# Two graph attention layers and a masked attention layer over 64 graphs: weight preparation cut into pieces inside the software pipeline, and the layer norms' last step in three-operand form

### Which function is being tuned?

```python
h = jnp.maximum(_layernorm(x, axis=-1), 0.0)
x = x + gnn(adj, h, W1, att_src1, att_dst1, b1, W2, att_src2, att_dst2, b2)
h = jnp.maximum(_layernorm(x, axis=-1), 0.0)
x = x + attention(h, adj, Wq, Wk, Wv, Wo)

def gat_layer(x, mask, W, a_src, a_dst, bias, concat):
    xl = (x @ W).reshape(B, N, H, F)
    asrc = jnp.einsum('bnhf,hf->bnh', xl, a_src)
    adst = jnp.einsum('bnhf,hf->bnh', xl, a_dst)
    e = jax.nn.leaky_relu(asrc[:, :, None, :] + adst[:, None, :, :], 0.2)
    attn = jax.nn.softmax(jnp.where(mask[..., None], e, -1e9), axis=1)
    out = jnp.einsum('bsdh,bshf->bdhf', attn, xl)
    out = out.reshape(B, N, H * F) if concat else out.mean(axis=2)
    return out + bias

def gnn(adj, x, W1, att_src1, att_dst1, b1, W2, att_src2, att_dst2, b2):
    mask = (adj > 0) | jnp.eye(N, dtype=bool)[None]
    h = jax.nn.elu(gat_layer(x, mask, W1, att_src1, att_dst1, b1, concat=True))   # 4 heads of 128
    return gat_layer(h, mask, W2, att_src2, att_dst2, b2, concat=False)           # 1 head of 256

def attention(x, adj, Wq, Wk, Wv, Wo):                                           # 8 heads of 32
    q, k, v = heads(x @ Wq), heads(x @ Wk), heads(x @ Wv)
    scores = jnp.where(adj != 0, einsum('bhnd,bhmd->bhnm', q, k) / sqrt(32), -inf)
    out = einsum('bhnm,bhmd->bhnd', softmax(scores), v).reshape(b, n, d)
    return jax.nn.relu(out) @ Wo
```

### What does the change do?

Every piece of the preparation becomes a function of its own in the engines' lists, run for graph 0 alone (`once`), at the place and in the step that its lag gives. The order of the functions that were there, and their PSUM banks, stay. The scale chains and the column sums of W2 get room in banks 1, 4 and 3, with one-time waits (`after_once`) in the matmuls that write these banks later. W1 is loaded ahead of x, and the two attention vectors of layer 1 and b1 are loaded from ScalarE's queue with semaphores of their own; W1's largest value waits for W1 alone. The last step of both layer norms, (x - mean) * rstd, is a scalar_tensor_tensor whose third operand is rstd broadcast over the 256 columns, where it was a tensor_scalar with two per-partition scalars.

```diff
+def after_once(eng, sem, g, lag, value=1):
+
+    if 0 <= g.n + lag and g.n < LAGS:
+        eng.wait_ge(sem, value)
...
+        W2_SUMS = bank[:, 3]
+        PREP = {"w1": bank[:, 1], "proj": bank[:, 4]}
...
+        def once(function):
+
+            def first(g):
+                if g.n == 0:
+                    function(g)
+            return first
...
@@ SyncE and ScalarE: the first loads
-            for n in range(2):
-                sp.dma_start(x_in[:, n, :], x[n]).then_inc(x_here[n], 16)
             for k in range(KD):
                 sp.dma_start(w1[:, k, :, 0:HF // 2], W1[k * 128:(k + 1) * 128, :].rearrange("p (a c) -> p a c", a=2)).then_inc(s["w1_in"], 16)
-            for k in range(2):
-                sp.dma_start(att1[:, k, :], (att_src1, att_dst1)[k].rearrange("h f -> (h f)").partition_broadcast(128)).then_inc(s["w1_in"], 16)
-            sp.dma_start(b1_all[:, :], b1.partition_broadcast(128)).then_inc(s["w1_in"], 16)
-            sp.dma_start(x_in[:, 2, :], x[2]).then_inc(x_here[2], 16)
+            for n in range(3):
+                sp.dma_start(x_in[:, n, :], x[n]).then_inc(x_here[n], 16)
             sp.dma_start(adj_in[:, 0, :], adj[0]).then_inc(adj_here[0], 16)
...
@@ GpSimd
-                (e3_last_halves, 9), (masks, 3), (e3_first_halves, 8), (rsqrt1, 2), (rsqrt2, 6), (diagonal2, 5),
+                (e3_last_halves, 9), (split_low1, 6), (products_w2, 3), (masks, 3), (split_low2, 8), (split_low3, 9),
+                (picks, 0), (e3_first_halves, 8), (split_low0, 5), (products_w1, 1), (rsqrt1, 2), (rsqrt2, 6), (diagonal2, 5),
                 (normalise, 4),
-            ], graphs), before={3: lambda: (products_w1(), picks()), 4: products_w2, 5: lambda: (split_low(0), split_low(1)), 6: lambda: split_low(2), 7: lambda: split_low(3)})
...
@@ ScalarE
+            for k in range(2):
+                act.dma_start(att1[:, k, :], (att_src1, att_dst1)[k].rearrange("h f -> (h f)").partition_broadcast(128)).then_inc(s["att1_in"], 16)
+            act.dma_start(b1_all[:, :], b1.partition_broadcast(128)).then_inc(s["b1_in"], 16)
...
-                (v_copy, 9), (relu1, 3), (gat2_leaky, 6), (att_copy, 10), (abT_copy, 4), (gat1_copy, 5), (gat2_exp, 6),
-                (gat1_leaky, 4), (mha_exp_first, 8), (elu_exp, 5), (gat2_copy, 6), (mha_exp_last, 8), (qk_copy, 7),
-                (gat1_exp, 4), (relu2, 6),
-            ], graphs), before={5: lambda: (split_high(0), split_high(1)), 6: lambda: split_high(2), 7: lambda: split_high(3)})
+                (v_copy, 9), (split_high3, 9), (relu1, 3), (split_high2, 8), (gat2_leaky, 6), (att_copy, 10), (abT_copy, 4),
+                (gat1_copy, 5), (gat2_exp, 6), (gat1_leaky, 4), (mha_exp_first, 8), (elu_exp, 5), (gat2_copy, 6),
+                (mha_exp_last, 8), (qk_copy, 7), (split_high1, 5), (gat1_exp, 4), (split_high0, 4), (relu2, 6),
+            ], graphs))
...
@@ VectorE (the helper power_of_two and the functions that called it, as pieces)
+            def rows_of_largest(n, first, last):
+
+                rows, column = last - first, list(turned).index(n)
+                dve.wait_ge(turned[n], 1)
+                dve.tensor_reduce(row_largest[0:rows, column:column + 1], PREP[n][0:rows, 0:128], AX.X, ALU.max).then_inc(row_set[n], 1)
+                dve.wait_ge(row_set[n], 1)
+                dve.tensor_scalar(largest_diag[0:rows, first:last], ident[0:rows, 0:rows], row_largest[0:rows, column:column + 1], None,
+                                  ALU.mult).then_inc(diag_set[n], 1)
+
+            def powers_of_two(n, first, last):
+
+                dve.wait_ge(spread[n], 1)
+                dve.tensor_scalar(power[:, first:last], PREP[n][:, 128:128 + last - first], 2.0 ** -60, None, ALU.max).then_inc(power_set[n], 1)
+                dve.wait_ge(power_set[n], 1)
                 bits = power[:, first:last].bitcast(I32)
-                dve.tensor_scalar(bits, bits, 0x7f800000, None, ALU.bitwise_and).then_inc(s["power_set"], 1)
-                dve.wait_ge(s["power_set"], 2 * n + 2)
-                dve.tensor_scalar(scale[:, first:last].bitcast(I32), bits, -1.0, float(254 << 23), ALU.mult, ALU.add).then_inc(s["scale_set"], 1)
-
-            def prepare_w1():
-                dve.wait_ge(s["w1_in"], 16 * 5)
-                dve.wait_ge(s["ident_set"], 5)
-                dve.tensor_reduce(largest[:, 0:1], w1[:, :, :, high], AX.XYZ, ALU.max, apply_absolute_value=True).then_inc(s["largest_set"], 1)
+                dve.tensor_scalar(bits, bits, 0x7f800000, None, ALU.bitwise_and).then_inc(power_set[n], 1)
+                dve.wait_ge(power_set[n], 2)
+                dve.tensor_scalar(scale[:, first:last].bitcast(I32), bits, -1.0, float(254 << 23), ALU.mult, ALU.add).then_inc(scale_set[n], 1)
...
+            @once
+            def w1_largest(g):
+                dve.wait_ge(s["w1_in"], 16 * KD)
+                dve.tensor_reduce(largest[:, 0:1], w1[:, :, :, high], AX.XYZ, ALU.max, apply_absolute_value=True).then_inc(s["largest_w1"], 1)
...
+            @once
+            def w1_products(g):
+                dve.wait_ge(s["w1_in"], 16 * KD)
+                dve.wait_ge(s["att1_in"], 16 * 2)
                 for k in range(KD):
                     dve.tensor_tensor(prod[:, 2 * k, :].rearrange("p (a c) -> p a c", a=2), w1[:, k, :, high],
                                       att1[:, 0, :].rearrange("p (a c) -> p a c", a=2), ALU.mult).then_inc(s["w1_prod"], 1)
+
+            @once
+            def w1_sums(g):
...
+            @once
+            def w1_row(g):
+                dve.wait_ge(s["ident_set"], 5)
+                rows_of_largest("w1", 0, 2)
+
+            @once
+            def w1_scale(g):
+                powers_of_two("w1", 0, 2)
+                dve.wait_ge(scale_set["w1"], 1)
...
-            def prepare_w2():
+            @once
+            def proj_largest(g):
                 dve.wait_ge(s["proj_in"], 16 * 4)
                 dve.tensor_reduce(largest[:, 2:6], proj[:, :, :, :].rearrange("p k m n -> p m k n"), AX.XY, ALU.max,
-                                  apply_absolute_value=True).then_inc(s["largest_set"], 1)
-                dve.wait_ge(s["w2_prod"], 4)
-                for j in range(2):
-                    dve.tensor_reduce(w2[:, :, D + j:D + j + 1], prod2[:, 2 * j:2 * j + 2, :].rearrange("p b (a c) -> p b a c", a=2),
-                                      AX.X, ALU.add).then_inc(s["w2_set"], 1)
-                power_of_two(1, 2, 6)
+                                  apply_absolute_value=True).then_inc(s["largest_proj"], 1)
+
+            @once
+            def proj_row(g):
+                rows_of_largest("proj", 2, 6)
+
+            @once
+            def proj_scale(g):
+                powers_of_two("proj", 2, 6)
...
+            def w2_sums(g):
+                dve.wait_ge(s["w2_in"], 16 * 4)
+                dve.wait_ge(s["w2_prod"], 4)
+                for j in range(2):
+                    dve.tensor_reduce(w2[:, :, D + j:D + j + 1], prod2[:, 2 * j:2 * j + 2, :].rearrange("p b (a c) -> p b a c", a=2),
+                                      AX.X, ALU.add).then_inc(s["w2_set"], 1)
+
+            @once
+            def w2_shift(g):
 
                 dve.wait_ge(s["w2_in"], 16 * 4)
                 dve.wait_ge(s["w2_summed"], 1)
-                dve.tensor_tensor(b2_all[:, :], b2_all[:, :], X2[:, 0:D], ALU.subtract).then_inc(s["shift2_set"], 1)
-                dve.tensor_copy(shift2[:, :], X2[:, D:D + 2]).then_inc(s["shift2_set"], 1)
+                dve.tensor_tensor(b2_all[:, :], b2_all[:, :], W2_SUMS[:, 0:D], ALU.subtract).then_inc(s["shift2_set"], 1)
+                dve.tensor_copy(shift2[:, :], W2_SUMS[:, D:D + 2]).then_inc(s["shift2_set"], 1)
...
                 done(dve, s[rstd_set], g)
                 free(dve, s[free_sem], g)
-                dve.tensor_scalar(z[:, g.two, which, :], src, mv[:, g.two, which, 0:1], rstd[:, g.two, which:which + 1],
-                                  ALU.subtract, ALU.mult).then_inc(s[z_set], 1)
+                dve.scalar_tensor_tensor(out=z[:, g.two, which, :], in0=src, scalar=mv[:, g.two, which, 0:1],
+                                         in1=rstd[:, g.two, which:which + 1].to_broadcast((128, D)),
+                                         op0=ALU.subtract, op1=ALU.mult).then_inc(s[z_set], 1)
...
-                (xl2_evac, 6), (relu2_low, 7), (ab_high, 4), (v_low, 9), (ab_low, 4), (xl_evac, 4), (gat2_scores, 6),
-                (mha_max, 8), (att_low, 10), (relu1_low, 3), (residual2, 11), (norm1_moments, 2), (gat1_scores, 4), (elu, 5),
-                (gat2_recip, 6), (variance1, 2), (residual1, 6), (norm2_moments, 6), (variance2, 6), (qk_low, 7),
-                (ab2_evac, 5), (norm2_apply, 6), (gat1_recip, 4), (att_norm, 9), (norm1_apply, 2),
-            ], graphs), before={3: lambda: (prepare_w1(), prepare_b1()), 4: prepare_w2})
+                (xl2_evac, 6), (relu2_low, 7), (ab_high, 4), (v_low, 9), (ab_low, 4), (xl_evac, 4), (w1_row, 3),
```

(132 more changed lines are left out.)

25 lines of the change are left out of this document (16 added, 9 removed).

### What did one profiled run look like?

How to read it: one execution, slowest core, us unless ns; L and a number is a source line. 1 busy time by engine, 2 the same in 40 slices (tenths; PEclk the granted TensorE clock), 3 DMA queues, 4 the chain that set the end, 5 groups by cost and what they waited for, 6 DMA issues and landing times.

```text
span 772.6 us, 26496 instructions
## 1 busy us (share of the span) xinstructions
PE 716.3 (93%) x8398; PEld 593.4 (77%) x8398; DVE 681.4 (88%) x2017; ACT 591.6 (77%) x1865; POOL 515.8 (67%) x733
## 2 busy tenths in 40 slices
PE   0389999999999999999999999999999999999973
PEld 0157788888888888888888888888888888788852
DVE  4758899999999999999999999999999989999873
ACT  0167888888888778888888788788888888788752
POOL 5456777676767676667667766676677767766551
PEclk9999999999999999999999999999999999999996
DMA  6111555666578566557766656766655666655464
GB/s 197 33 37 43 106 112 112 121 110 118 118 117 115 116 112 113 119 114 115 122 110 118 112 124 115 115 110 120 114 119 116 113 119 106 112 118 105 89 110 89
DMA packets 270423, 84.70 MB, mean 110 GB/s; under 512 B 242896, under 2 KB 269904, under 8 KB 270288
## 3 DMA queue, kind: packets, MB, share of 16 engines
q1 hardware_dynamic: 270288, 83.02, 57.8%
HBM read 15.86 MB, written 8.39 MB: 31 GB/s over the span
## 4 chain that ended last, share of the span: by engine, by line
PE 75%; DVE 9%; DMA 5%; issue 4%; SPq 3%; ACT 1%; POOL 1%; DVEq 0%; ACTq 0%; POOLq 0%
PE bank L815 28%; PE bank L840 11%; PE bank L986 7%; PE bank L947 6%; DMA hT<-h_split 4%; PE bank L966 3%; PE bank L929 3%; PE bank L936 3%; PE bank L866 3%; PE bank L891 2%; PE bank L889 2%; PE bank L881 2%; SPq L276 1%; DVE top L756 1%; PE bank L874 1%
## 5 line engine op out<-in xcount | busy, mean ns | idle before, releaser
L497 ACT ACTIVATE e<-bank,nmx,q_power 128x128 f32<-128x128 f32 x512 | 194.7, 481 | 5.1 <-DVE nmx L761 5.1
L372 POOL CAST e_split<-e 128x512 f16<-128x512 f32 x128 | 82.4, 643 | 118.6 <-ACT e L497 118.6
L374 POOL TENSOR_TENSOR e_split<-e,e_split 128x512 f16<-128x512 f32 x128 | 151.7, 1185 | 10.3
L840 PE MATMUL bank<-w,h1T 128*128 128x258 f32 x512 | 122.8, 382 | 0.7 <-DVE shift L599 0.7
L386 POOL TENSOR_TENSOR rstd<-var,minus_half 128x1 f32<-128x1 f32 x128 | 71.7, 560 | 66.6 <-DVE var L625 66.6
L815 PE MATMUL bank<-w_split,hT 128*128 128x260 f16 x768 | 98.2, 278 | 12.3 <-DMA hT<-h_split 11.9
L840 PEld LDWEIGHTS bank<-w,h1T 128*128 128x128 f32 x512 | 96.6, 190 | 16.6 <-DVE h1T L655 1.6
L448 ACT ACTIVATE eT<-lr,nmx 128x128 f32<-128x128 f32 x256 | 102.7, 458 | 0.8 <-DVE nmx L713 0.8
L815 PE MATMUL bank<-h2T,proj_split 128*128 128x128 f16 x1536 | 97.4, 220 | 1.6 <-DMA h2T<-h_split 1.6
L815 PEld LDWEIGHTS bank<-h2T,proj_split 128*128 128x128 f16 x1536 | 92.0, 99 | 3.7 <-DMA h2T<-h_split 2.4
L815 PEld LDWEIGHTS bank<-w_split,hT 128*128 128x128 f16 x768 | 71.1, 98 | 24.5 <-issue 7.0
(11 more groups left out here) (116 smaller groups left out, 1921.7 us busy)
## 6 DMA issues: line engine op xcount, KB each, us to landing
x_in<-in_x_dram SPq DMA_DIRECT2D x64, 128.0 KB, 2.3
out_dram<-x_out SPq DMA_DIRECT2D x64, 128.0 KB, 2.0
adj_in<-in_adj_dram SPq DMA_DIRECT2D x64, 64.0 KB, 2.5
e3T<-e_split SPq DMA_TRANSPOSE x128, 3.1
hT<-h_split SPq DMA_TRANSPOSE x64, 2.4
h2T<-h_split SPq DMA_TRANSPOSE x64, 2.5
attT<-att_split SPq DMA_TRANSPOSE x64, 2.8
w<-in_L_gnn_W_dram SPq DMA_DIRECT2D x2, 256.0 KB, 3.1
```

The costliest lines, as they stand in the source:

```text
L372: pool.tensor_copy(e3_split[:, g.two, half, 0], e).then_inc(s[high_set], 1)
L374: pool.tensor_tensor(e3_split[:, g.two, half, 1], e, e3_split[:, g.two, half, 0], ALU.subtract).then_inc(s[low_set], 1)
L497: ins = act.activation(e3[:, g.two, h, :], S[:, h // 4, (h % 4) * N:(h % 4 + 1) * N], ACT.Exp, bias=nmx3[:, g.two, h:h + 1], scale=q_power ...
L840: ins = pe.matmul(X2[:, 0:D + 2], h1T[:, g.two, k * F:(k + 1) * F], w2[:, k, :], start=k == 0, stop=k == H - 1)
```

### How fast was the old version?

| | |
|---|---|
| median time | 775.59 us (773.32 to 776.01) |
| the profiled execution's own time | 774.69 us, with a span of 772.6 us |
| TensorE matmul (PE) | 716.3 us busy, 93% of the span |
| VectorE (DVE) | 681.4 us busy, 88% |
| ScalarE (ACT) | 591.6 us busy, 77% |
| GpSimd (POOL) | 515.8 us busy, 67% |
| granted TensorE clock, mean | 0.989 of full speed |
| chain of waits that ended last | PE 75%, DVE 9%, DMA 5%, issue 4%, the SyncE queue 3% |

### Faster or slower?

New time over old: 0.9894, so faster.

The changed kernel took 766.28 us (median of 5 runs, 763.73 to 768.98) where the kernel before took 775.52 us (773.32 to 776.01). The ratio is 0.9894, with a 95% interval from 0.9873 to 0.9914: 1.1% faster. The execution whose trace is read here is the slowest of the five (768.98 us, span 767.1 us), so the traces differ by 5.5 us of span where the medians differ by 9.2 us.

A forecast was written before the change was run, and what follows sets the result against it. It took a serial chain to bound the start and TensorE the full stretch, the tail staying: 775.6 - 7 - 1.5 = 767.1 us. It predicted 767 us, 761 to 772.5 us in 8 of 10 cases.

The forecast's parts named there:

- the filling of the pipeline: Kernel's start, one serial chain before graph 0 goes on: L663 from 33.74 to near 23 us, net about -7 us.
- the start: From first loads to L663: first project1 at 19.5 us, L663 10.7 us sooner, net about -7 us after later costs.
- the new norm form: Norms' last step, full stretch: VectorE gains about 0.5 us per graph, some 30 us in all; counted as -1.5 us.
- The two savings that it counted: Before the first project1: W1 and vectors about 3 us sooner; low half of h transposed before W1's splitting, another 3 us.
- The give-back: One and two steps after the start: W2 sums cost 2.35 us before a relu remainder, projections' scale chain about 1.5 us.
- TensorE sets the pace: Full stretch: TensorE is the limit, busy 596.30 of 600 us, so at most 3.7 us can be had there.
- the full stretch: The part behind the start, with TensorE busy 596.30 of 600 us; -1.5 us was counted there.

### Why was the prediction right?

It forecast 767 us and faster by over 0.5%; measured were 766.28 us and 1.1%. The main cause was the one named: the filling of the pipeline. Yet three terms were off, in both directions, and that the number was met to 1 us is luck: the start was worth about 11.4 us with the old norm form, where 7 us were counted, and the new norm form cost about 3 us, where a gain of 1.5 us was counted.

**Main cause: the preparation no longer stands between the first graph's project1 and what follows it.** Before, VectorE prepared W2 and the projections from 25.93 us on, beside the first project1 and for 5 us behind it, and the copy that lets graph 0 go on came at 33.74 us; changed, at 26.15 us. With only the W2 and projection pieces moved, and the old norm form, the kernel took 769.44 us against 774.78 (ratio 0.9937). With all pieces, the old loads and the old norm form it was 765.72 us (0.9889). With the new loads as well it was 763.04 us (0.9853), which is 11.4 us of 774.78; the last two intervals (0.987 to 0.9909, 0.983 to 0.9875) touch.

**The start was mis-sized.** The prediction put the first project1 at 19.5 us; it came at 23.18 us, where it was 26.00. The two savings that it counted came nearly in full. VectorE's first reduction over W1 started 2.5 us sooner (8.53 us instead of 11.06) where about 3 were counted. The low half of h is now made ahead of W1's splitting: project1 had started 3.5 us after the end of the splitting, waiting for the transpose of h, and now starts 0.06 us after it. The step that failed was to leave VectorE's own chain for W1 as long as it was. From the start of that reduction to the end of the splitting it had taken 11.5 us and now took 14.6. The last splitting and the scale operation, before and changed:

```profile
19.45 0.41 DVE L547 TENSOR_SCALAR scale<-power 128x2 int32<-128x2 int32 x1
...
20.83 1.69 DVE L571 SCALAR_TENSOR_TENSOR w_split<-w,scale,w_split 128x512 f16<-128x512 f32 x4
```

```profile
19.01 1.10 DVE L609 TENSOR_SCALAR scale<-power 128x2 int32<-128x2 int32 x1
...
21.10 2.02 DVE L649 SCALAR_TENSOR_TENSOR w_split<-w,scale,w_split 128x512 f16<-128x512 f32 x4
```

Two things lie in the 3.1 us more: parts of the first graphs' norms now run between the pieces (one of them the 1.22 us step at 15.30 us), and GpSimd's W2 products, 5.02 us long from 15.06 us, run beside the scale chain. How the 3.1 us divide between them was not tested. So the first copy gained 7.6 us and not 10.7.

Nor did W1 itself come sooner by being first in its queue. The profile's page gives 6.1 us from issue to landing for a W1 load where it was 3.1 us; W1, x and the three broadcasts were under way together on two queues. With all pieces and the old norm form, the reduction started at 8.37 us with the new loads and at 5.73 us with the old ones; but there the products behind it had to wait for the attention vectors until 11.04 us, and the first copy came 1.8 us later.

**The give-back was a further gain.** The prediction charged about 3.7 us for the W2 sums and the projections' scale chain one and two steps later. The lead grew instead, from 7.6 us at graph 1 to 9.6 us at graph 2. Before, the column sums of W2 stood inside the first project2, in its own bank, and that project2 waited for VectorE to copy them out:

```profile
47.40 0.42 DVE L598 TENSOR_TENSOR b_all<-b_all,bank 128x256 f32<-128x256 f32 x1 [2.11 <-PE bank L802]
...
47.95 2.01 PE L840 MATMUL bank<-w,h1T 128*128 128x258 f32 x8 [0.65 <-DVE shift L599]
```

Changed, the sums run in bank 3 from 36.65 us, while ScalarE and VectorE make graph 0's elu, and project2 follows at 38.40 us. A cost was moved to a place where its engine was waiting anyway, which the chain of waits of the kernel before would have shown: 2.0 us of sums and 0.5 us of copies lie on it one after another.

**The three-operand form cost time instead of saving it.** The prediction took the 451 ns of another three-operand operation of that size and expected 0.5 us less of VectorE per graph, and 1.5 us of time. Alone, the new form made the kernel slower by 0.34% (777.66 us, interval 0.17% to 0.51%); the changed kernel without it took 763.04 us, a ratio of 0.9853 to the kernel before, against 0.9894 with it. The failed step was the comparison: the 451 ns operation was not held up by GpSimd (none of them took over 0.5 us from 100 to 700 us), and the norms' steps stand beside GpSimd's products. Layer 2's step did get shorter, 604 to 486 ns, but layer 1's got longer, 803 to 964 ns, because it ends behind GpSimd's 1.04 us product, and then 0.28 us behind it in the median where tensor_scalar ended 0.15 us behind it. With the new form in layer 1's norm only, the kernel took 768.84 us, a ratio of 0.9936: layer 1's step is the one that costs. At the start of the changed kernel, with GpSimd idle, the same step took 0.47 us, and beside GpSimd's W2 products 1.22 us. The Trainium skill, page SBUF — State Buffer, section "Who interferes with whom", says that a VectorE instruction with two SBUF inputs contends with a GpSimd instruction that reads SBUF, that tensor_scalar can contend in its two-port mode as well, and that the one that issues first holds the shared ports for its whole instruction while the other waits. The trace agrees that one of the two waits: mostly layer 2's step with the old form (0.65 us, the diagonal 0.40), the diagonal with the new one (0.64 us, the step 0.48). The step's record starts 0.10 us ahead of the diagonal's in both, so the records do not show what decides the order.

**"TensorE sets the pace" was only nearly true.** The prediction took VectorE's time in the full stretch for nearly free because TensorE was 99% busy. But a step also has a loop through VectorE: from the aggregation of layer 2, through both norm steps, to the `ab_split` that TensorE transposes. From the start of residual1 to the end of that `ab_split`, over 100 to 700 us, VectorE took on average 5.22 us before and in the changed kernel with the old form, 5.31 us in the changed kernel, and 5.35 us with the new form in layer 1 only. In the traces the mean period of graphs 8 to 60 was 11.01 and 11.00 us with the old form, 11.09 us in the changed kernel and 11.05 us with the new form in layer 1 only; the median was 10.97 us in all but the last, where it was 11.02 us and TensorE's transpose waited for VectorE in 33 steps, 6.0 us in all. So with the new form in layer 1 only, VectorE is seen to hold the step. In the changed kernel the median is that of before, and what is lost sits in single steps: 9 of 52 were longer than 11.4 us, against 4 before, and one was shorter than 10.85 us, against 4 before and 9 with the old form in the changed kernel; such short steps could make up for late ones. That the longer VectorE part is what prevents the catching up fits these counts, but was not tested by itself; and one trace of each kernel is thin, for the kernel with only the new loads, whose median time was that of before, lost 2.9 us in its trace over the same graphs with the old form. A rival stands beside it: TensorE's weight loads waited 7.9 us in all for the transpose of h in the changed kernel, against 4.7 us before and 4.2 us with the old form in the changed kernel, but also 8.0 us in that kernel with only the new loads. So the cost of the new form in time is measured, and the way from VectorE's longer step to it stays open for the changed kernel.

### What carries over to other kernels?

One-time work ahead of a pipeline is worth cutting where an engine's queue makes the first tile wait behind it; compare, tile by tile, when the first ones pass a fixed point, and see that the lead is still there at the end. Loads, order and pieces are one thing: W1 loaded first brought nothing (775.64 us against 774.78) while a norm stood ahead of W1's preparation. Cut into pieces, a chain can also get longer, by what runs between them and beside them on other engines. The length of an operation is that of its place: compare forms of a VectorE operation with GpSimd doing what it does there, and ask whether the loop through that engine is really slack before its time is called free.

### What did the runs show of the hardware?

A VectorE operation and a GpSimd product, both from SBUF to SBUF, held each other up: a three-operand step that took 0.47 us alone took mostly 0.93 to 0.98 us beside a 1.04 us product and ended 0.28 us behind it, and a 0.40 us product took 0.64 us beside a 0.48 us step. Even a tensor_scalar over 128x2 values took 1.10 us beside GpSimd's products over 128x512 values, and 0.17 to 0.41 us where these did not run. SyncE's issue of a store took 0.57 us in most steps and up to 1.95 us in some: in the changed kernel the one of 1.95 us at 351.44 us put the next transpose at 353.48 us, and TensorE waited 0.49 us for it.
